# Adding the causal mask of the turned scores on TensorE instead of selecting on GpSimd, with rearranged loads

### What is the reference?

```python
# cond:  x @ weight[adapter_ids].T
# attn:
scores = jnp.einsum('bhqd,bhkd->bhqk', q, k) / math.sqrt(HEAD_DIM)   # 32 heads of 16, 8 key heads
causal = k_pos <= q_pos
final = jnp.where(allowed, scores, NEG)     # at 128 tokens allowed is causal
attn = jax.nn.softmax(final, axis=-1)
out = jnp.einsum('bhqk,bhkd->bhqd', attn, v)
# cond2: x @ W.T + b + 2 * (x @ A) @ B
# ffn:   down(silu(gate(x)) * up(x)),  each  x @ ((q - 7.5) * scale).T + 0.02 * x @ A @ Bm
x = x + attn(cond(x));  x = x + ffn(cond2(x))
```

### Which lines change?

The turned scores get their mask before the exponential: a matmul of `later` (0, and -2^100 where the key comes after the query) with the unit matrix, broadcast over the four query groups, opens each accumulation, and the score product is added to it. GpSimd's selects and TensorE's fillers between the turned scores go. GpSimd takes over the normalisation and low part of one more sequence from VectorE. The packing of query tiles and the store of the shift rows are split in another order, half of the shift rows being sent by ScalarE's queue. x of the first half comes in one transfer from ScalarE's queue, ahead of everything on it; seven small constant loads become two. The feed-forward's low-rank residents are loaded during attention, into space of their own, where before three batches shared one space in turn.

```diff
@@ -81,15 +82,13 @@
         dnB = sb("dnB", [P, H], F32R)
         k4 = sb("k4", [P, PAIRS, T], F32R)
 
-        rope = sb("rope", [P, 2, S], F32)
-        eyef = sb("eyef", [P, P], F32)
+        table = sb("table", [P, TABLES], F32)
         warm = sb("warm", [P, P], BF16)
-        keyrow = sb("keyrow", [P, 6], F32)
         maskr = sb("maskr", [P, 1, S], F32R)
         maskd = sb("maskd", [P, 2, S], F32R)
+        later = sb("later", [P, S], F32R)
+        eyer = sb("eyer", [P, 1, S], F32R)
         ones2 = sb("ones2", [P, 2, 32], F32)
-        scale = sb("scale", [P, 2 * I_TILES + KB], F32)
-        bias2 = sb("bias2", [P, KB], F32)
         ids_sb = sb("ids_sb", [1, 2 * B], I32)
 
         xres = sb("xres", [P, KB, T], F32)
...
@@ -128,7 +131,7 @@
         stage_flat = stage[:, :, :].rearrange("p a n -> p (a n)")
         slots_flat = slots[:, :, :].rearrange("p a n -> p (a n)")
         raw_proj = slots_flat[:, 0:KB * PROJ * P].rearrange("p (k n) -> p k n", k=KB)
-        maskf = slots_flat[:, 3584:3584 + 3 * S]
+        maskf = slots_flat[:, 3584:3584 + 4 * S]
 
         adapter = [raw[:, 4096:6144], raw[:, 6144:8192], stage_flat[:, 0:2048], stage_flat[:, 2048:4096]]
         raw_w2 = stage_flat[:, 0:2048].rearrange("p (k n) -> p k n", k=KB)
@@ -136,8 +139,11 @@
         raw_wo = raw_wow[:, 1, :, :]
         raw_B = stage_flat[:, 2048:2048 + IP]
         raw_dB = stage_flat[:, 2048 + IP:2048 + IP + H]
-        raw_dA = stage_flat[:, 2048 + IP:2048 + IP + I_TILES * R].rearrange("p (n r) -> p n r", r=R)
-        raw_guA = stage_flat[:, 2048:3072].rearrange("p (w k c r) -> p w k c r", w=2, k=KB, c=4)
+        raw_guA = slots_flat[:, 3072:4096].rearrange("p (w n) -> p w n", w=2)
+        raw_uB = slots_flat[:, 1024:1024 + IP]
+        raw_dA = slots_flat[:, 1024 + IP:1024 + IP + I_TILES * R]
+        guA_rows = raw_guA.rearrange("p w (k c r) -> p w k c r", k=KB, c=4)
+        dA_rows = raw_dA.rearrange("p (n r) -> p n r", r=R)
         U_SLOT = (2, 3, 6, 7)
 
         R_SLOT = (2, 4, 5, 6, 7)
...
@@ -316,13 +320,10 @@
                         sp.dma_start(adapter[0][:, H * k:H * k + H],
                                      cond_w[bass.ds(a, 1), :, H * k:H * k + H].rearrange("a p n -> p (a n)")
                                      ).then_inc(s_w0[k], 16)
-                    load_x(0, 1)
                     load_adapter(0, 1)
-                    load_x(0, 2)
                     load_adapter(0, 2)
                     for k in range(KB):
                         sp.dma_start(raw_proj[:, k, :], proj_w[:, PROJ * P * k:PROJ * P * (k + 1)]).then_inc(s_rawp[k], 16)
-                    load_x(0, 3)
                     load_adapter(0, 3)
                     sp.dma_start(raw_wow[:, 1, :, :].rearrange("p k n -> p (k n)"), wo_w).then_inc(s_raw[0], 16)
                     sp.wait_ge(s_k4, 1)
...
@@ -335,13 +336,20 @@
                     sp.wait_ge(s_klo, u + 1)
                     sp.dma_start(packed(k4[:, :, at], 1), slots[:, 2, at]).then_inc(s_kpack[h], 16)
 
-                def pack_q(h, j):
+                def pack_hi(h, j):
                     u, at = 2 * i + h, pair_tokens(h)
                     sp.wait_ge(s_qhi, u * GROUPS + j + 1)
                     for c in (0, 1):
                         sp.dma_start(packed(q4[:, :, j, at], c), f(sq[:, j, at])).then_inc(s_pack[h], 16)
+
+                def pack_lo(h, j):
+                    u, at = 2 * i + h, pair_tokens(h)
                     sp.wait_ge(s_qlo, u * GROUPS + j + 1)
                     sp.dma_start(packed(q4[:, :, j, at], 2), slots[:, R_SLOT[1 + j], at]).then_inc(s_pack[h], 16)
+
+                def pack_q(h, j):
+                    pack_hi(h, j)
+                    pack_lo(h, j)
 
                 def load_lora():
                     for b in range(NB):
...
@@ -353,7 +361,7 @@
 
                 def load_shift(b):
                     sp.wait_ge(s_shift, i * NB + b + 1)
-                    for r in range(2):
+                    for r in range(2 if b == 1 else 1):
                         row = 64 * r + 3
                         sp.dma_start(f(q4[row:row + 1, :, :, S * b:S * b + S]),
                                      f(shift[8 * r:8 * r + 8, b % 2, :])).then_inc(s_srow[b % 2], 16)
@@ -369,25 +377,26 @@
                 load_shift(0)
                 pack_k(1)
                 pack_q(1, 0)
+                pack_hi(1, 1)
                 load_shift(1)
-                pack_q(1, 1)
+                pack_lo(1, 1)
                 pack_q(1, 2)
                 pack_q(1, 3)
                 load_shift(2)
                 load_w2()
                 load_shift(3)
+                if i == 0:
+                    for h in range(2):
+                        sp.wait_ge(s_kpack[h], 16 * 3)
+                        sp.wait_ge(s_pack[h], 16 * 3 * GROUPS)
+                    sp.wait_ge(s_vtr, 2)
+                    for r, (dst, src) in ((1, (raw_B, gB)), (1, (raw_dB, dB)), (2, (raw_uB, uB)), (2, (raw_dA, dA)),
+                                          (3, (raw_guA[:, 0], gA)), (3, (raw_guA[:, 1], uA))):
+                        sp.dma_start(dst, src).then_inc(s_raw[r], 16)
                 load_lora()
                 if i == 0:
-                    for r, parts in enumerate([[(0, gB), (IP, dB)], [(0, uB), (IP, dA)], [(0, gA), (512, uA)]]):
-
-                        if r:
-                            sp.wait_ge(s_reshi, (1, 3, 7)[r])
-                            sp.wait_ge(s_reslo, (0, 3, 5)[r])
-                        for at, src in parts:
-                            sp.dma_start(stage_flat[:, 2048 + at:2048 + at + src.shape[1]],
-                                         src).then_inc(s_raw[r + 1], 16)
-                    sp.wait_ge(s_reshi, 8)
-                    sp.wait_ge(s_reslo, 6)
+                    sp.wait_ge(s_reshi, 3)
+                    sp.wait_ge(s_reslo, 3)
                 for m in range(W_CHUNKS):
                     s = wi(m)
                     if m < 2:
...
@@ -439,30 +448,32 @@
                     nc.scalar.activation(guB[:, 0, :], raw_B, ACT.Copy).then_inc(s_reshi, 1)
                     nc.scalar.activation(dnB[:, :], raw_dB, ACT.Copy).then_inc(s_reshi, 1)
                 elif r == 2:
-                    nc.scalar.activation(guB[:, 1, :], raw_B, ACT.Copy).then_inc(s_reshi, 1)
+                    nc.scalar.activation(guB[:, 1, :], raw_uB, ACT.Copy).then_inc(s_reshi, 1)
                     for c in (0, 1, 3):
-                        nc.scalar.activation(dnA[:, :, c, :], raw_dA, ACT.Copy).then_inc(s_reshi, 1)
+                        nc.scalar.activation(dnA[:, :, c, :], dA_rows, ACT.Copy).then_inc(s_reshi, 1)
                 else:
-                    nc.scalar.activation(guA[:, :, :, :, :], raw_guA, ACT.Copy).then_inc(s_reshi, 1)
-
-
+                    nc.scalar.activation(guA[:, :, :, :, :], guA_rows, ACT.Copy).then_inc(s_reshi, 1)
+
+
+            act.dma_start(xres[:, :, :].rearrange("p k n -> p (k n)"),
+                          xT[0].rearrange("p k n -> p (k n)")).then_inc(s_x[0], 16)
             act.wait_ge(s_wc[1], 16)
-            for dst, src in ((keyrow[:, :], key_rows), (maskf[:, 0:2 * S], mask_q), (maskf[:, 2 * S:3 * S], mask_k)):
-                act.dma_start(dst, src).then_inc(s_mask, 16)
-            for dst, src in ((rope[:, :, :], rope_tab), (eyef[:, :], eye),
-                             (scale[:, :], scales), (bias2[:, :], c2_b)):
-                act.dma_start(dst, src).then_inc(s_const, 16)
+            act.dma_start(table[:, :], tables).then_inc(s_const, 16)
+            act.dma_start(maskf, masks).then_inc(s_mask, 16)
             act.wait_ge(s_zeros, 1)
             nc.scalar.activation(lorah[:, :], vpad[:, :, :, :].rearrange("p b g n -> p (b g n)")[:, 0:T],
                                  ACT.Copy).then_inc(s_lzero, 1)
 
             def masks_hi():
-                act.wait_ge(s_mask, 16 * 3)
+                act.wait_ge(s_mask, 16)
+                act.wait_ge(s_const, 16)
                 act.wait_ge(s_ones, 1)
                 nc.scalar.activation(k4[:, :, :], f(k4[:, :, :]), ACT.Copy, scale=keyrow[:, 5:6]).then_inc(s_k4, 1)
                 nc.scalar.activation(maskd[:, :, :].rearrange("p a n -> p (a n)"), maskf[:, 0:2 * S],
                                      ACT.Copy).then_inc(s_maskr, 1)
                 nc.scalar.activation(maskr[:, 0, :], maskf[:, 2 * S:3 * S], ACT.Copy).then_inc(s_maskr, 1)
+                nc.scalar.activation(later[:, :], maskf[:, 3 * S:4 * S], ACT.Copy).then_inc(s_maskr, 1)
+                nc.scalar.activation(eyer[:, 0, :], eyef, ACT.Copy).then_inc(s_maskr, 1)
 
             for i in range(HALVES):
                 def input_hi(h, m):
@@ -510,6 +521,9 @@
                     nc.scalar.activation(shift[:, b % 2, :].rearrange("p (j h n) -> p h j n", j=2, h=2),
                                          bank[at][0:NH // 2, 0:2 * S].rearrange("p (h j n) -> p h j n", j=2, h=2),
                                          ACT.Copy, scale=-1.0).then_inc(s_shift, 1)
```

(146 more changed lines are left out.)

### What did one profiled run look like?

How to read it: one execution, slowest core, us unless ns; L and a number is a source line. 1 busy time by engine, 2 the same in 40 slices (tenths; PEclk the granted TensorE clock), 3 DMA queues, 4 the chain that set the end, 5 groups by cost and what they waited for, 6 DMA issues and landing times.

```text
span 363.5 us, 5618 instructions
## 1 busy us (share of the span) xinstructions
PE 343.0 (94%) x2049; PEld 262.0 (72%) x2049; DVE 229.7 (63%) x358; ACT 169.4 (47%) x321; POOL 150.0 (41%) x167
## 2 busy tenths in 40 slices
PE   5989979999989999999999998898999999999995
PEld 2989853237868888888889986331798888888884
DVE  0056777856756489996251668696632648999624
ACT  0176377675325466774001435766530446777300
POOL 7036687773910023334033426868392002333400
PEclk9899999999999999999999999999999999999999
DMA  5993323331227533336068142342303334333003
GB/s 147 389 372 120 104 89 120 134 107 62 82 75 250 193 136 118 117 122 255 0 177 286 59 160 90 110 139 68 113 0 117 112 105 128 118 115 128 18 1 115
DMA packets 25324, 46.82 MB, mean 129 GB/s; under 512 B 3026, under 2 KB 16722, under 8 KB 24018
## 3 DMA queue, kind: packets, MB, share of 16 engines
q1 hardware_dynamic: 24290, 46.07, 37.3%
q10 hardware_dynamic: 1008, 0.41, 0.4%
HBM read 36.37 MB, written 2.10 MB: 106 GB/s over the span
## 4 chain that ended last, share of the span: by engine, by line
PE 70%; DMA 7%; ACT 6%; POOL 5%; DVE 5%; SPq 4%; issue 2%; ACTq 1%; DVEq 0%; POOLq 0%
PE bank L1346 11%; PE bank L1347 11%; PE bank L1045 7%; PE bank L1046 6%; PE bank L1047 6%; PE bank L1377 5%; PE bank L1376 5%; POOL ring L735 4%; PE bank L1067 3%; PE bank L1351 3%; PE bank L1188 3%; ACT ring L572 2%; DMA stage<-in_cond_w_dram 2%; DMA raw<-in_cond_w_dram 2%; PE bank L1164 2%
## 5 line engine op out<-in xcount | busy, mean ns | idle before, releaser
L1346 PE MATMUL bank<-arena,wf 128*128 128x512 f32 x176 | 68.5, 389 | 0.0
L1347 PE MATMUL bank<-arena,wf 128*128 128x512 f32 x176 | 68.5, 389 | 0.0
L735 POOL TENSOR_SCALAR_AFFINE_SELECT ring<-ring 128x512 f32<-128x512 f32 x64 | 41.0, 667 | 16.4 <-ACT ring L572 16.1
L572 ACT ACTIVATE ring<-bank 128x512 f32<-128x512 f32 x64 | 34.6, 593 | 17.8 <-PE bank L1164 17.8
L758 POOL TENSOR_TENSOR xc<-slots,xc 128x512 fp32r<-128x512 f32 x8 | 11.0, 1374 | 74.9 <-ACT xc L632 74.9
L615 ACT ACTIVATE wf<-stage 128x512 fp32r<-128x512 int32 x32 | 20.1, 631 | 44.5 <-PE bank L1351 38.3
L1347 PEld LDWEIGHTS bank<-arena,wf 128*128 128x128 f32 x176 | 33.0, 188 | 6.9
L1346 PEld LDWEIGHTS bank<-arena,wf 128*128 128x128 f32 x176 | 33.0, 188 | 6.8
L840 DVE TENSOR_REDUCE mx<-bank 128x4 f32<-128x512 f32 (+1 forms) x48 | 30.6, 680 | 8.4 <-PE bank L1138 6.0
L1002 DVE SCALAR_TENSOR_TENSOR slots<-slots 128x512 f32<-128x512 f32 x22 | 34.6, 1573 | 0.8
L860 DVE RECIPROCAL nrm<-bank 128x128 f32<-128x128 f32 x32 | 28.5, 926 | 7.9 <-PE bank L1188 7.9
(11 more groups left out here) (146 smaller groups left out, 818.9 us busy)
## 6 DMA issues: line engine op xcount, KB each, us to landing
stage<-in_gu_q_dram SPq DMA_DIRECT2D x22, 512.0 KB, 3.6
stage<-in_dn_q_dram SPq DMA_DIRECT2D x10, 512.0 KB, 3.2
stage<-in_cond_w_dram SPq DMA_DIRECT2D x4, 1024.0 KB, 9.3
arena<-arena SPq DMA_DIRECT2D x32, 128.0 KB, 2.1
raw<-in_cond_w_dram SPq DMA_DIRECT2D x3, 1024.0 KB, 7.3
xres<-in_xT_dram SPq DMA_DIRECT2D x8, 256.0 KB, 3.8
arena<-slots SPq DMA_DIRECT2D x16, 128.0 KB, 2.1
stage<-in_c_w_dram SPq DMA_DIRECT2D x2, 1024.0 KB, 5.1
```

The source lines that it names most:

```text
L572: nc.scalar.activation(exps(i, s), bank[ST_BANK[(8 * b + n) % 3]][:, :], ACT.Exp, scale=QK_SCALE).then_inc(s_exp, 1)
L735: nc.gpsimd.affine_select(out=p, in_=p, compare_op=ALU.is_ge, fill=0.0, base=0, pattern=[[0, GROUPS], [1, S]], channel_multiplier=-1).then ...
L1346: mm(ps[w][:, :], wt[:, w, k, :], xb[:, 0, k, :], start=(k == 0), stop=False)
L1347: mm(ps[w][:, :], wt[:, w, k, :], xb[:, 1, k, :], start=False, stop=(k == KB - 1))
```

### How fast was the old version?

| | |
|---|---|
| time before, median of 3 (lowest to highest) | 369.83 us (368.16 to 370.21) |
| the profiled execution's own time | 365.49 us |
| its span | 363.5 us |
| TensorE busy | 343.0 us (94%) |
| VectorE busy | 229.7 us (63%) |
| ScalarE busy | 169.4 us (47%) |
| GpSimd busy | 150.0 us (41%) |
| GpSimd's selects (L735), 64 | 41.0 us, 667 ns each |
| attention stage, second half, 222 to 241 us | TensorE busy 15.72 us |
| attention stage, second half, 241 to 259 us | TensorE busy 17.01 us |

### Did it help?

The edit cost 1.2% of the run time.

The changed kernel takes 373.10 us (median of 6 executions, 371.87 to 373.66) against 368.35 us for the kernel before (median of 6): the ratio is 1.0119, with a 95% interval of 1.0084 to 1.0154. It is slower by 1.2%, about 4.7 us.

A forecast was written before the change was run, and what follows sets the result against it. TensorE was taken to bound the kernel, 343.0 of 363.5 us busy. From 369.8 us, attention adds 4.5 us (11.8 us net work, 7.3 us filling idle time) and 3.1 us returns elsewhere: 371.2 us, range 366.5 to 376 us.

The forecast's parts named there:

- the term that was mis-sized: Attention stages: 64 added mask passes of 512 columns cost TensorE 0.227 us each, the feed-forward's rhythm, 14.5 us together.
- Fillers: Attention stages: twelve filler passes go, estimated at the mask passes' price, saving 2.7 us; net TensorE work added 11.8 us.
- Idle time filled: Attention stages of both halves: TensorE fills 7.3 of 8.8 idle us with the added work.
- The strongest way to the other side: Attention's first parts follow GpSimd and ScalarE; nearly all 6.6 idle us and 2 us of second parts take mask passes: 366.5 us.
- Sum for attention: Both attention stages together grow by 4.5 us, after idle time takes up part of the added TensorE work.
- What comes back outside: Outside the attention stages, the low-rank wait, the start's waits and the x load together give back about 3.1 us.
- The low-rank wait: First half: the 1.7 us wait for the low-rank rows goes, since the residents now land during attention.
- waits for the projection's low parts: Start: 1.0 us of these waits should mostly go, as ScalarE issues three transfers instead of seven.
- some tenths: Start: the single large load of x, in longer pieces, may give back some tenths of a us.

The follow-up runs named there:

- the five variants of it: Changed kernel with selects back (365.75 us), no mask (360.93 us), each mask pass twice (386.96 us), 64-row mask passes (363.97 us), or bf16 mask operands (370.05 us).

### Why was the prediction right in direction and short in size?

The forecast was 371.2 us, 1.4 us above the median of 369.8 us that it started from, with slower by over 0.5% as the most probable of three outcomes (0.42). Measured was 373.1 us, inside the range, and a slowdown of 4.7 us instead of 1.4. The direction was right for the reason given: work added to TensorE, which bounds the kernel, outweighed what came back. The size was not, and that the number lies well inside the range has luck in it: the first traces of the two kernels are 7.4 us apart, and 369.8 + 7.4 would have been 377.2 us, above the range's end at 376. The kernel before turned out to have a median of 368.35 us, and the changed kernel kept the full clock more of the time; the forecast had neither.

**The main cause.** The mask passes make the kernel slower, since they add work to TensorE, which bounds it, and take work from GpSimd, which doesn't. With GpSimd's selects put back and everything else of the change kept, the kernel took 365.75 us instead of 373.10. The other edits alone made it 0.6% faster than before, part of it by a steadier clock.

**What a mask pass costs: the term that was mis-sized.** The prediction took 0.227 us for each, the feed-forward's rhythm, 14.5 us for 64. In the trace a pair holds TensorE for 0.66 us, so 32 pairs are 21.1 us, 6.6 us more. With every pass issued twice the second one cost 0.23 us, so the rhythm was right for a pass behind one of its own form. Each pair pays 0.20 us more, since it stands between 32-column products and 64-row scores: its first weight load isn't covered by a running matmul, and neither is the next form's. With the mask's operands in bf16, whose weight load takes 96 ns instead of 188 ns, the pair took 0.53 us and the kernel 370.05 us, still 0.4% slower than before the change. With mask passes in the scores' own form of 64 rows (half of the mask left out) the loads followed at 0.11 us and the kernel took 363.97 us. The Trainium skill, "TensorEngine Tiling (Array Packing)", section "Key Properties", says that changing the tiling mode, not just the tile, drains TensorE. The trace agrees in that a pair of another form pays 0.20 us and passes of one form pay nothing. But the forms were the same with bf16 operands, and 0.13 us of the 0.20 went, so at most 0.07 us of it can be such a drain alone. That the load does the rest is likely, not shown: the streamed matrix changed its type as well.

**Fillers.** The twelve that went were taken at 2.7 us. In the trace of the kernel before a pair of them stood for 0.53 us, 3.2 us for six pairs, so 0.5 us more was saved than reckoned. One pair, and the value products behind it (start us, us, engine, line, operation, tiles, form):

```profile
70.37 0.60 PE L1052 MATMUL bank<-warm 128*128 128x512 bf16 x2
70.90 1.07 PE L1177 MATMUL bank<-ring,vpad 128*32 128x512 f32 x8
```

**Idle time filled.** The prediction expected 7.3 of 8.8 us to be filled. Measured: 7.1 us, from 8.7 to 1.6 us in the two stages. The strongest way to the other side was that a chain through GpSimd and ScalarE and not TensorE set the first part of each stage, for 366.5 us. It did not happen: TensorE was busy for 36.7 of 37.5 us of each stage. Its sum was also wrong: with 8.6 us of passes in gaps and two more us gained at the start, the prediction's own terms give 367.9 us.

**Sum for attention.** Passes 21.1, fillers -3.2, gaps -7.1: 10.8 us by these terms. Measured, with the first pair that stands ahead of the stage, were 4.04 + 4.12 + 0.44 + 0.42 = 9.0 us. Most of the 1.8 us between lies in how idle time is counted: from start to start, the passes that both kernels have in the two stages took 63.7 us before and 55.0 us after, 8.6 us less, where the idle time fell by 7.1. The profile counts a 512-column pass as busy for 0.39 us, while the next one can start after 0.23 us, so a gap that closes gives back more than its idle time. The forecast was 4.5 us.

**What comes back outside.** The low-rank wait was to vanish with the earlier residents and did: from the low-rank products to the feed-forward's first low-rank pass it is 17.15 us instead of 18.99, 1.84 us less (forecast 1.7). At the start 1.0 us of waits for the projection's low parts and some tenths were forecast. That wait stayed at 1.0 us, yet the picked layer of the fourth sequence began 1.75 us earlier than in the first trace of the kernel before (30.38 against 32.13 us). The reason in the trace is not the x load: ScalarE issued seven transfers from 13.82 to 17.09 us before, two from 13.10 to 13.93 us after, and so began its first split of the inputs at 15.79 instead of 18.96 us. Not all of the 1.75 us is the change's: its issues began 0.7 us earlier because the transfer ahead of them had landed, and in a second trace of the kernel before they began at 12.75 us. There TensorE started the projections at 20.82 us, 0.5 us behind the changed kernel, and then lost about 1.5 us more while the granted clock was 0.50 for 3.4 us. By these two traces the change's own gain at the start is estimated at 0.7 to 1.8 us.

**Three effects that the prediction didn't have.** The feed-forward's rhythm grew from 4.08 to 4.13 us for 18 passes, 0.53 us for the gated part of each half and 0.23 us for the rest of it, 1.5 us in all. It is in all six traces of kernels with the changed tiles (the changed kernel and the five variants of it) and in neither trace of the kernel before. The change moved tiles in memory, and a cause there is likely, but only argued; no run isolates it. From the last matmul's start to the end of the span it is 5.3 us in those six and 4.6 us in the two of the kernel before, 0.7 us more, also without a known cause. The third effect goes the other way. The two first traces are 7.4 us apart, the medians 4.7. The kernel before had a mean granted clock of 0.976 to 0.994 over 29 executions timed beside the last variants, with a median of 0.983, and its first trace, at 0.994, is among its fastest; the changed kernel had 0.994 to 1.0. In one trace of the kernel before the clock fell to 0.59 for 8.4 us behind gaps of 0.3, 0.4 and 1.3 us, and the stage took 2.2 us longer. The changed kernel has one gap of 0.31 us there. Of 48 executions of the kernel before, the twelve with a mean clock of 0.990 or more took 367.0 us in the median, the 29 under 0.985 took 369.2 us. So, by this comparison, some 1.5 us came back because the clock holds, and the rest of the 2.7 us is mostly that the first trace was a fast one even for its clock. The comparison goes by clock alone and isolates nothing else. Holding the clock isn't owed to the mask passes alone: with the selects back, 0.9 us its longest gap in that part, the kernel ran at 0.995 too.

### What carries over to other kernels?

- Work moved off an idle engine onto the bounding one must fit into that engine's gaps. Count the gaps (8.7 us here) against the price of the work where it will stand (21 us), before asking what chain gets shorter.
- Price a matmul by a row with the same neighbours, not by a rhythm of equals. A pair of another form in between paid 0.20 us, 6.4 us over 32 pairs, where the term for attention was 4.5 us short. Put work in its neighbours' form, or give it operands in bf16 where the values are exact in it (3.0 us back here, not enough to pay).
- When one commit holds two ideas, time them apart. Here the other edits gave 3.0 us by the medians, which the mask took back twice over. And compare at equal clock: the trace of the kernel with only the other edits was no shorter than the trace of the kernel before, 363.5 us each.

### What was not expected of the hardware?

- TensorE's weight load ran ahead of running matmuls within a form (0.11 us apart) and didn't across forms, with the loader idle for 0.36 us.
- Two traces of one kernel, with the same gaps in the same places (0.32, 0.38 and 1.3 us), differ in the granted clock: 1.00 in one, 0.59 for 8.4 us in the other. The kernel before spreads over 365.2 to 371.9 us in 29 executions, against 371.9 to 373.7 us in six of the changed kernel, and its slower executions are mostly those with the lower mean clock.
- The same 18 matmuls take 4.08 or 4.13 us, reproducibly, depending on the kernel around them, while the output projection went the other way: its last 84 passes took 10.06 us from the first start to the last before and 9.92 us after. This stays open.
